# Last batch of a four-layer residual kernel: second-layer value sums earlier, layer-norm rows centred and scaled on VectorE

## The edit

In the last batch alone, PV1 of tiles 2 and 3 stand earlier in the order of steps. A new step U forms (y - mean) * gamma in one VectorE pass, once the sum of squares of that tile is done. SCALE is now also on VectorE, one pass that forms U's result * rstd + x1, in place of a VectorE pass in NORM and two POOL passes. X3T, LOW and LORA are laid in another order around the second NORM. The other seven batches keep the old steps.

```diff
--- before.py
+++ after.py
@@ -207,15 +207,16 @@
     norm = {t: [("NORM", t, n) for n in range(NORM_PIECES)] for t in (0, 2)}
     cut = ORDER_L1.index(("PV1", 1)) + 1
     return (ORDER_L1[:cut]
-            + [("X2T", 0), ("HID", 0), ("X2T", 1), ("PV1", 2), ("ADP", 0), ("HID", 1), ("SQ", 0),
-               ("PV1", 3), ("ADP", 1), ("SQ", 1), ("X2T", 2)] + norm[0]
-            + [("HID", 2), ("X2T", 3), ("SCALE", 0), ("HID", 3), ("X3T", 0), ("SCALE", 1), ("ADP", 2), ("LOW", 0),
-               ("X3T", 1), ("SQ", 2), ("ADP", 3), ("LOW", 1), ("SQ", 3)] + norm[2]
-            + [("LORA", 0), ("LORA", 1), ("SCALE", 2), ("X3T", 2), ("SCALE", 3), ("LOW", 2), ("X3T", 3),
-               ("LORA", 2), ("LOW", 3), ("LORA", 3)])
-
-
-ADAPTER_STEPS = set(order_mid(True, False))
+            + [("X2T", 0), ("PV1", 2), ("HID", 0), ("X2T", 1), ("PV1", 3), ("ADP", 0), ("HID", 1), ("X2T", 2), ("SQ", 0),
+               ("U", 0), ("ADP", 1), ("SQ", 1), ("U", 1), ("HID", 2), ("X2T", 3)] + norm[0]
+            + [("SCALE", 0), ("SCALE", 1), ("HID", 3), ("ADP", 2), ("SQ", 2), ("ADP", 3), ("U", 2), ("SQ", 3), ("U", 3),
+               ("X3T", 0), ("X3T", 1), ("LOW", 0), ("LOW", 1)] + norm[2]
+            + [("SCALE", 2), ("LORA", 0), ("SCALE", 3), ("X3T", 2), ("LORA", 1), ("X3T", 3), ("LOW", 2), ("LORA", 2),
+               ("LOW", 3), ("LORA", 3)])
+
+
+
+ADAPTER_STEPS = set(order_mid(True, False)) | {("U", t) for t in range(NT)}
 
 
 def plan_banks():
@@ -554,7 +555,7 @@
                             wait_full(eng, ("X2T", t), i)
                             eng.wait_ge(xb_done, i * NT + t + 1)
                             eng.tensor_tensor(x1[:, t, :], x1[:, t, :], br[:, :], ALU.add).then_inc(xg_done, 1)
-                    elif step[0] == "SCALE":
+                    elif step[0] == "SCALE" and head:
                         t = step[1]
                         eng.wait_ge(normed, i * NT + t + 1)
                         eng.tensor_tensor(y[:, t % 2, :], y[:, t % 2, :], gr[:, :], ALU.mult).then_inc(scaled, 1)
@@ -1019,7 +1020,7 @@
                 eng.scalar_tensor_tensor(out=x1[:, t, :], in0=tile_of(step, i), scalar=rrec[:, t:t + 1],
                                          in1=x1[:, t, :], op0=ALU.mult, op1=ALU.add).then_inc(read(step, i), 1)
 
-            def norm_piece(t, piece, i):
+            def norm_piece(t, piece, head, i):
 
                 si = st[:, :, :].bitcast(I32)
                 var, r, c, c_int, r_int = st[:, :, 3], st[:, :, 4], st[:, :, 5], si[:, :, 5], si[:, :, 4]
@@ -1047,7 +1048,7 @@
                     else:
                         op = eng.tensor_tensor(r, r, c, ALU.mult)
                     op.then_inc(newton, 1)
-                if piece == NORM_PIECES - 1:
+                if piece == NORM_PIECES - 1 and head:
                     eng.wait_ge(newton, base + NEWTON)
                     for n in range(2):
                         eng.tensor_scalar(y[:, n, :], y[:, n, :], st[:, n, 1:2], st[:, n, 4:5], ALU.add, ALU.mult
@@ -1145,7 +1146,20 @@
                         eng.tensor_scalar(st[:, t % 2, 1:2], st[:, t % 2, 0:1], -1.0 / D, None, ALU.mult
                                           ).then_inc(mean_done, 1)
                     elif kind == "NORM":
-                        norm_piece(step[1], step[2], i)
+                        norm_piece(step[1], step[2], head, i)
+                    elif kind == "U":
+                        t = step[1]
+                        eng.wait_ge(par_in, i * 96 + 96)
+                        eng.wait_ge(sq_done, i * NT + t + 1)
+                        eng.scalar_tensor_tensor(out=y[:, t % 2, :], in0=y[:, t % 2, :], scalar=st[:, t % 2, 1:2],
+                                                 in1=gr[:, :], op0=ALU.add, op1=ALU.mult).then_inc(normed, 1)
+                    elif kind == "SCALE" and not head:
+                        t = step[1]
+                        eng.wait_ge(newton, i * (NT // 2 * NEWTON) + t // 2 * NEWTON + NEWTON)
+                        eng.wait_ge(normed, i * NT + t + 1)
+                        eng.wait_ge(xg_done, i * NT + t + 1)
+                        eng.scalar_tensor_tensor(out=x1[:, t, :], in0=y[:, t % 2, :], scalar=st[:, t % 2, 4:5],
+                                                 in1=x1[:, t, :], op0=ALU.mult, op1=ALU.add).then_inc(x3_done, 1)
                     elif kind == "X3T":
                         t = step[1]
                         wait_full(eng, step, i)
```

## What the kernel has to compute

```python
x = x + L0(x, f)   # attention with 16 heads, projections Wq, Wk, Wv, Wo
x = x + L1(x, f)   # softmax((x + bias) @ f.T) @ f, one head of 512
h = relu(x @ W1 + b1) @ W2 + b2; z = x + h          # L2, the adapter
x = x + (z - mean(z)) * rsqrt(var(z) + 1e-5) * gamma + beta
x = x + (x @ A.T) @ B.T + emb                       # L3, low rank 16
```

## Baseline

| what | value |
|---|---|
| median of 3 runs | 1296.07 us |
| profiled execution, its own time | 1295.73 us |
| span of the profiled execution | 1294.0 us |
| PE busy | 1257.0 us (97%) |
| DVE busy | 864.2 us (67%) |
| ACT busy | 847.8 us (66%) |
| POOL busy | 490.0 us (38%) |

### Its profile

How to read it: one execution, slowest core, us unless ns; L and a number is a source line. 1 busy time by engine, 2 the same in 40 slices (tenths; PEclk the granted TensorE clock), 3 DMA queues, 4 the chain that set the end, 5 groups by cost and what they waited for, 6 DMA issues and landing times.

```text
span 1294.0 us, 19231 instructions
## 1 busy us (share of the span) xinstructions
PE 1257.0 (97%) x6697; PEld 523.5 (40%) x6697; DVE 864.2 (67%) x1561; ACT 847.8 (66%) x1795; POOL 490.0 (38%) x428
## 2 busy tenths in 40 slices
PE   7999999999999999999999999999999999999996
PEld 4332454325543354433544245442454324543243
DVE  6886459764697538975389743987449855597544
ACT  5887359863598536975379742888339873598631
POOL 6604353233631246331552416514344143532024
PEclk9999999999999999999999999999999999999996
DMA  6303522225224153142421333213432136222020
GB/s 217 83 6 107 124 57 66 79 80 99 52 63 122 37 98 68 47 125 63 86 58 50 117 79 77 58 50 108 98 75 66 46 95 124 50 66 90 4 33 33
DMA packets 156142, 98.85 MB, mean 76 GB/s; under 512 B 107338, under 2 KB 130182, under 8 KB 156046
## 3 DMA queue, kind: packets, MB, share of 16 engines
q1 hardware_dynamic: 155984, 97.61, 30.9%
q10 hardware_dynamic: 62, 0.01, 0.0%
HBM read 40.81 MB, written 8.40 MB: 38 GB/s over the span
## 4 chain that ended last, share of the span: by engine, by line
PE 69%; DVE 15%; ACT 12%; issue 2%; POOL 1%; DMA 1%; SPq 0%; ACTq 0%; POOLq 0%; DVEq 0%
PE bank L478 25%; PE banks L478 13%; PE banks L1443 8%; DVE nmx L1095 8%; PE bank L1459 7%; ACT banks L816 5%; PE banks L1378 4%; ACT big L867 4%; PE bank L1280 3%; PE bank L1406 2%; PE bank L1411 2%; PE bank L1433 2%; PE bank L1469 1%; DVE y L1053 1%; ACT bank L896 1%
## 5 line engine op out<-in xcount | busy, mean ns | idle before, releaser
L816 ACT ACTIVATE banks<-banks,nmx 128x512 f32<-128x512 f32 x512 | 341.2, 682 | 40.2 <-DVE nmx L1095 37.8
L1095 DVE TENSOR_REDUCE nmx<-banks 128x1 f32<-128x512 f32 x512 | 329.2, 687 | 19.5 <-PE banks L1378 18.6
L867 ACT ACTIVATE big<-banks 128x1024 f32<-128x1024 f32 x256 | 248.0, 1021 | 54.4 <-PE banks L1443 53.4
L478 PE MATMUL bank<-fT,w_hi 128*128 128x512 f16 x768 | 255.7, 379 | 0.6 <-DVE fT L1009 0.6
L1378 PE MATMUL banks<-KQ 97*128 97x512 f16 x512 | 195.6, 382 | 8.1 <-ACT banks L816 7.9
L513 POOL TENSOR_TENSOR split<-tiles_in,ones 128x512 f16<-128x512 f32 x56 | 62.0, 1108 | 224.7 <-DMA xT<-split 205.7
L1443 PE MATMUL banks<-KQ 98*128 98x512 f16 x512 | 143.5, 383 | 3.6 <-DVE q L1116 0.2
L478 PE MATMUL bank<-fT,w_lo 128*128 128x512 f16 x384 | 145.4, 379 | 0.0
L513 POOL TENSOR_TENSOR half<-qk,ones 128x512 f16<-128x512 f32 x64 | 68.4, 1069 | 200.6 <-ACT qk L798 192.5
L1459 PE MATMUL bank<-big,V 128*32 128x512 f32 x1024 | 136.4, 605 | 0.0
L588 POOL TENSOR_TENSOR x<-x,bo_rows 128x512 f32<-128x512 f32 x32 | 39.9, 1275 | 206.5 <-DMA x<-in_x_dram 206.5
(11 more groups left out here) (154 smaller groups left out, 1822.0 us busy)
## 6 DMA issues: line engine op xcount, KB each, us to landing
KQ<-half SPq DMA_DIRECT2D x384, 64.0 KB, 2.0
tiles_in<-in_x_dram SPq DMA_DIRECT2D x32, 256.0 KB, 7.7
x<-in_x_dram SPq DMA_DIRECT2D x8, 1024.0 KB, 5.7
out_dram<-x SPq DMA_DIRECT2D x32, 256.0 KB, 2.0
tiles_in<-in_fside_BxSxS_dram SPq DMA_DIRECT2D x28, 256.0 KB, 3.8
w<-in_L_cond_W_dram SPq DMA_DIRECT2D x16, 256.0 KB, 4.5
b2r<-in_L_cond_b_dram SPq DMA_DIRECT2D x8, 256.0 KB, 4.3
gr<-in_L_cond_gamma_dram SPq DMA_DIRECT2D x8, 256.0 KB, 5.5
```

Source lines behind the costliest of these rows:

```text
L478: mm = eng.matmul(out_ap, pairs[n][0], pairs[n][1], start=(first and n == 0), stop=(last and n == len(pairs) - 1))
L816: eng.activation(bank(step, i)[:, v, :], bank(step, i)[:, v, :], ACT.Exp, bias=nmx[:, t, h:h + 1], accum_out=esum[:, t, h:h + 1]).then_inc ...
L867: eng.activation(big[:, n % 2, 2 * u:2 * u + 2, :], bank(step)[:, :, :], ACT.Exp).then_inc(read(step), 1)
L1095: eng.tensor_reduce(nmx[:, t, h:h + 1], bank(step, i)[:, v, :], AX_X, ALU.max, negate=True).then_inc(max_done, 1)
```

## A guess before measuring

Only the last 45 us could change, bound by one tile's dependent steps, chiefly the Newton chain with two scaling stages. Terms -1.5 - 2.8 + 1.3, about -3 us, gave 1293.0 us, range 1289.0 to 1296.0.

## On the chip

The edit hardly moved the run time (-0.26%).

The median after is 1293.93 us over 22 runs (1291.18 to 1299.68); beside them the kernel before took 1296.32 us (22 runs). The ratio is 0.9974, 95% interval 0.9964 to 0.9985: about 2.4 us less by the medians.

What follows compares the result with a forecast made beforehand.

Steps and rivals of the forecast that it cites:

- The first chain was to start near 1263.7 in place of 1261.80: Last batch, ahead of the first pair's Newton chain: a 2.75 us value sum and two 0.7 us U passes delay its start.
- The chain itself takes the same 3.1 us: The first pair's Newton chain on VectorE in the last batch was to keep its length of 3.1 us.
- Tile 1 was to be ready near 1268 in place of 1271, and the second chain to end about 1.5 us earlier: Behind the first chain: two VectorE passes replace 1.0 us on VectorE and four POOL passes of about 1.3 us each.
- One VectorE pass was to make tile 2 ready behind the second chain, 2.8 us saved: Behind the second chain: tile 2, ready 3.5 us after it before, now needs one VectorE pass of about 0.7 us.
- Some 1.3 us were to be given back: TensorE tail: LORA of tile 1 costs some 2 us at clock 0.50, less roughly 0.7 us formerly waited for tile 3.
- The sum: Last batch: second chain 1.5 us earlier, 2.8 us saved behind it, 1.3 us given back on TensorE; about -3 us.
- the granted clock: TensorE, 0.54 and 0.50 in two stretches before; if kept near 1.00, tail products halve and another 3 to 4 us go.

## Review

### Why the prediction was right in its time and wrong in a step

The forecast was 1293.0 us, in a range of 1289.0 to 1296.0; measured were 1293.93. The time was met, in part by luck: one term behind it was wrong by 4 us.

**The main cause.** The time fell because, behind each Newton chain (the 15 tiny VectorE operations that give 1/sqrt(var) for a pair of tiles), one VectorE pass per tile took the place of a VectorE pass and two POOL passes: from the end of the second chain to the next transposes it is 0.8 us for 3.5. It fell by only 2.4 us because the additions of beta that POOL keeps now meet the first chain, which grew from 3.1 to 7.1 us. How much of the 2.4 us is the shorter path and how much a better clock in the tail stays open, as the one pair of traces shows only 0.4 us. With these additions left out the kernel took 1291.04 us (ratio to the kernel before 0.9964, 0.9952 to 0.9976), with them moved to another place 1290.68 us (0.9960, 0.9945 to 0.9974); the whole change as it is has 0.9974 (0.9964 to 0.9985). How much the meeting costs is sharp in the traces and not in the times: the transposes of tile 2 begin 4.0 us earlier with the additions moved and 4.6 us earlier with them left out, but the times fall by 1.3 to 1.8 us by the ratios and by 2.9 to 3.3 us by the medians, and the intervals overlap.

The parts of the change by themselves: with the fused passes alone, in the old order, the kernel took 1295.80 us (0.9993, 0.9984 to 1.0003); with the same passes and POOL's beta additions moved out of the first chain's way 1292.06 us (0.9963, 0.9949 to 0.9977), 4.3 us under the 1296.39 us of the kernel before beside it. The new order alone, with POOL's scaling, took 1295.37 us (0.9995, 0.9985 to 1.0005). Those 4.3 us are not all path: in that run's trace the last sum begins 2.5 us earlier after the first value sum than in the kernel before (44.2 for 46.7), and some 0.95 us of this is the last product at the higher clock (1.12 us for 2.07). What the new order adds when both have the additions moved is 1.4 us by the medians, with intervals that overlap.

**The first chain was to start near 1263.7 in place of 1261.80.** Right: 1.8 us later, counted from the first value sum, for 1.9 forecast.

**"The chain itself takes the same 3.1 us."** This is the step that failed. It took 7.1 us. The prediction looked at how busy VectorE was and not at what POOL did beside it. POOL adds beta to a pair of tiles at the first step of NORM in its list; the new order puts the step for tiles 0 and 1 behind the last X2T, so the additions begin at 1263.92 us, just ahead of the chain's first operation at 1264.44. With SCALE gone from POOL, the additions for tiles 2 and 3 follow with nothing to wait for. Four operations of the chain then took 1.18 to 1.23 us each. With the additions left out the chain took 2.98 us, with them moved 2.99. By the Trainium skill, page "SBUF — State Buffer", section "Who interferes with whom", a VectorE instruction with two SBUF inputs contends with a GpSimd instruction that reads SBUF, one in a 2-port mode contends too, and whoever comes first holds the pair for the whole instruction. The trace agrees in the times: each of the four lasted about as long as one POOL pass of 1.26 us. The fourth has two inputs in SBUF; the first three have one, and that they ran in a 2-port mode is not shown.

**Tile 1 was to be ready near 1268 in place of 1271, and the second chain to end about 1.5 us earlier.** Missed with the step before: counted from the first value sum, tile 1 was ready 1.2 us later and the second chain ended 0.9 us later. The passes behind the first chain did take less: from the end of the chain to the end of tile 1's scaling went 6.0 us before (1264.93 to 1270.97) and 1.4 us after (1271.56 to 1272.97), which made up for the longer chain. With the beta additions moved, the second chain ended 3.0 us earlier than before (31.6 for 34.6), twice what was forecast.

**One VectorE pass was to make tile 2 ready behind the second chain, 2.8 us saved.** Right: from the end of the second chain to the transposes of tile 2 it was 3.5 us and is 0.8.

**Some 1.3 us were to be given back, as LORA of tile 1 now stands between the transposes of tiles 2 and 3.** Right in size in the profiled pair: the tail from those transposes to the last sum grew from 8.6 to 10.0 us, at the same low clock. The way was another in part: the transposes of tile 3 follow those of tile 2 by 2.6 us in both kernels, and what came 1.7 us later is LOW of tile 2 behind them. A run with this LORA ahead of both on TensorE (1292.48 us, 0.9970) cannot be told from the whole change, so the cause of the 1.4 us is read from the order of the rows and not shown by a run.

**The sum.** The forecast was -1.5 - 2.8 + 1.3, about -3 us. The same terms in the two profiled executions are +0.9, -2.7 and +1.4: the touched stretch is only 0.4 us shorter (46.7 to 46.4 us). Yet the medians are 2.4 us apart. The prediction had left the granted clock open. The profiled execution of the kernel after had a mean granted clock of 0.990 and was among its slower ones. Of its 22 runs the five at 0.990 took 1294.90 to 1296.62 us, of the eight from 0.992 to 0.994 seven took 1292.47 to 1295.80 and one 1299.68, and eight of the nine at 0.995 or 0.996 took 1291.18 to 1294.12 (the ninth 1295.32). Of the kernel before, 23 later runs with a clock on record had 0.991 to 0.994 and took 1295.05 to 1298.59 with no such order. The mean alone does not decide, though: with the fused passes alone in the old order, two runs at 0.996 took 1296.35 and 1297.12 us, longer than the eight at 0.993. What the clock can give in the tail a pair of traces shows: with LORA of tile 1 ahead of the transposes on TensorE the execution ran like the kernel after up to those transposes (36.5 and 36.4 us after the first value sum), its last LORA product took 1.13 us in place of 2.07, and from the transposes to the last sum it took 5.8 us in place of 10.0. That the faster runs of the kernel after had such a tail is argued, as they have no trace. So the time was met because two things that the sum did not hold came out against each other: a loss of 4.0 us in the chain, and, as far as can be argued, a better clock in many runs than in the trace.

### What to carry to other kernels

Before a chain of small dependent VectorE operations is called a fixed length, look at what POOL does in the same microseconds: here back-to-back POOL passes made each of four small operations as long as a pass (1.18 to 1.23 us in place of 0.16). When work is taken off an in-order engine or a marker step is moved, what is left on that engine starts earlier; ask what it will meet. And where the last stage is bound by single products, compare more than one trace of it, since here the clock alone moved a product from 2.07 to 1.12 us.

### What the runs showed of the hardware

In these traces VectorE and POOL took turns, one whole instruction each. A 128x2 operation of 0.16 us took 1.18 to 1.25 us beside 128x512 POOL passes of 1.26 us, for tensor_scalar (f32 and int32) and tensor_tensor alike; a scalar_tensor_tensor pass with both tensors in SBUF took 1.76 us in place of 0.75. POOL lost nothing to the small operations: of its four passes the three beside them alone took 1.26 or 1.27 us, as without company, and the first took 1.72 us, having begun while VectorE was in a U pass (1263.77 to 1264.52 us) with both tensors in SBUF. Passes that read one of their inputs from PSUM were not touched. In the kernel before, VectorE and POOL:

```profile
1270.93 2.50 POOL L556 TENSOR_TENSOR x<-x,br 128x512 f32<-128x512 f32 x2
...
1271.32 0.69 DVE L1141 SCALAR_TENSOR_TENSOR y<-bank,big 128x512 f32<-128x512 f32 x1 [1.02 <-PE bank L1411]
...
1272.95 0.69 DVE L1152 COPY big<-bank 128x512 f32<-128x512 f32 x1 [0.75 <-PE bank L1280]
```

The first VectorE row lies inside POOL's two passes, the second begins 0.48 us before their end (1273.43), and both keep their 0.69 us.
